# One wait of GpSimd fewer: the last sum of a row no longer follows VectorE's row work

### What does this kernel compute?

```python
def step(carry, x_row):
    inp = x_row + carry
    out = relu(conv_row(inp) + bias)      # conv along the row: 9 taps, 128 -> 128 channels
    return (out, out)
_, outs = scan(step, 0, rows_of(group_norm(x)))
x = x + outs
```

### Which lines change?

GpSimd no longer waits for `ends_ready`. It waits for `positive` alone.

```diff
-            def final(c, n, other, steps):
+            def final(c, n):
                 pool.wait_ge(positive_ready[c], n + 1)
-                pool.wait_ge(ends_ready[other], steps)
                 nc.gpsimd.tensor_tensor(x_row(c, n), positive[c][:, :, :], x_row(c, n),
                                         ALU.add).then_inc(row_final[c], 1)
 
             for c, n in TURNS:
-                final(c, n, c, min(n + 2, STEPS))
+                final(c, n)
```

### What does the profiler show before the change?

The page is one execution under the profiler, slowest core; times in us unless marked ns, Lnnn a source line. Parts: engine busy times, 40 slices in busy tenths (PEclk is TensorE's granted clock), DMA queues, the critical chain, the costliest instruction groups (busy, mean ns, idle before and its releaser), DMA issues.

```text
span 2364.3 us, 27200 instructions
## 1 busy us (share of the span) xinstructions
PE 2098.2 (89%) x8686; PEld 1640.9 (69%) x8686; DVE 2185.1 (92%) x3669; ACT 1200.6 (51%) x1858; POOL 545.8 (23%) x295
## 2 busy tenths in 40 slices
PE   1659999889999999988999999988999999999986
PEld 0447777667777777767777777776777777777764
DVE  4769999999999999999999999999999999999994
ACT  5545888533335788753334588853333333333320
POOL 0012222222222222222222222222222222222221
PEclk9879999999999999999999999999999999999998
DMA  9645566442334476533233476633233332333321
GB/s 364 219 156 167 202 242 216 164 144 96 103 106 154 167 253 214 208 127 130 87 122 124 148 246 211 221 123 118 84 126 100 110 125 84 125 105 105 105 84 42
DMA packets 218542, 356.24 MB, mean 151 GB/s; under 512 B 5280, under 2 KB 201888, under 8 KB 218400
## 3 DMA queue, kind: packets, MB, share of 16 engines
q1 hardware_dynamic: 218400, 354.51, 44.2%
HBM read 236.52 MB, written 117.96 MB: 150 GB/s over the span
## 4 chain that ended last, share of the span: by engine, by line
DVE 78%; issue 13%; PE 5%; DMA 2%; DVEq 1%; ACT 1%; POOLq 0%; POOL 0%; SPq 0%; ACTq 0%
DVE e L574 15%; DVE q L563 12%; DVE f L572 11%; DVE y L550 11%; DVE streams L582 8%; DVE streams L579 5%; DVE part L539 5%; DVE part L534 4%; DVE part L538 2%; DVE streams L577 2%; PE ends_ps L297 1%; PE one_ps L297 1%; DMA stat_in<-in_x 1%; PE minus_ps L297 1%; DVE y L544 1%
## 5 line engine op out<-in xcount | busy, mean ns | idle before, releaser
L288 POOL TENSOR_TENSOR xr<-positive,xr 128x800 f32<-128x800 f32 x288 | 544.4, 1890 | 1812.4 <-DVE streams L582 1614.1
L297 PE MATMUL ends_ps<-streams,w 128*128 128x272 f32 x3456 | 841.0, 393 | 12.1 <-DVE y L550 12.1
L297 PEld LDWEIGHTS ends_ps<-streams,w 128*128 128x128 f32 x3456 | 653.8, 189 | 153.4 <-issue 14.5
L297 PE MATMUL one_ps<-streams,w 128*128 128x272 f32 x1728 | 488.0, 420 | 147.5 <-DVE streams L577 147.3
L376 ACT ACTIVATE plus_one<-one_ps,bias_col 128x272 f32<-128x272 f32 x288 | 139.0, 483 | 774.9 <-PE one_ps L297 774.9
L297 PEld LDWEIGHTS one_ps<-streams,w 128*128 128x128 f32 x1728 | 313.7, 194 | 307.3 <-DVE streams L577 256.1
L297 PE MATMUL minus_ps<-streams,w 128*128 128x272 f32 x1728 | 455.8, 401 | 0.0
L297 PE MATMUL two_ps<-e,w 128*128 128x272 f32 x1728 | 443.5, 392 | 0.0
L366 ACT ACTIVATE xn<-xr,norm 128x300 f32<-128x300 f32 x768 | 423.9, 623 | 16.5 <-DMA xr<-in_x 13.8
L383 ACT ACTIVATE positive<-y 128x800 f32<-128x800 f32 x288 | 250.8, 871 | 332.0 <-DVE y L550 332.0
L297 PEld LDWEIGHTS minus_ps<-streams,w 128*128 128x128 f32 x1728 | 337.0, 195 | 75.1
(11 more groups left out here) (54 smaller groups left out, 688.5 us busy)
## 6 DMA issues: line engine op xcount, KB each, us to landing
stat_in<-in_x SPq DMA_DIRECT2D x128, 900.0 KB, 6.9
xr<-in_x SPq DMA_DIRECT2D x96, 1200.0 KB, 9.9
out<-xr SPq DMA_DIRECT2D x96, 1200.0 KB, 6.1
xn<-in_taps SPq DMA_DIRECT2D x1, 576.0 KB, 10.5
bias_col<-in_bias SPq DMA_DIRECT2D x1, 0.5 KB, 11.7
```

What stands on the lines that cost most here:

```text
L288: nc.gpsimd.tensor_tensor(x_row(c, n), positive[c][:, :, :], x_row(c, n), ALU.add).then_inc(row_final[c], 1)
L297: return nc.tensor.matmul(bank, weight, moving, start=start, stop=stop, skip_group_check=True)
```

### How long did it take before?

| | |
|---|---|
| time, median of 2 runs | 2362.8 us (2361.48 to 2364.11) |
| profiled execution: time / span | 2366.43 us / 2364.3 us |
| VectorE (DVE) busy | 2185.1 us, 92% |
| TensorE (PE) busy | 2098.2 us, 89% |
| ScalarE (ACT) busy | 1200.6 us, 51% |
| GpSimd (POOL) busy | 545.8 us, 23% |
| granted TensorE clock, mean | 0.979 |

### What was predicted before the run?

The prediction took VectorE to bound the kernel. It summed 2362.8 + 452 (holds of `f`) - 28 (statistics) = 2787 us, with 23 us more if `q` delays the sum, and put the time at 2795 us, range 2730 to 2850 us.

### What happened to the run time?

New time over old: 1.1547, so slower.

Without the wait the kernel takes 2730.05 us (median of 2 runs, 2729.04 to 2731.05), against 2362.8 us before. It is slower by 367 us. The ratio taken over the recorded runs is 1.1547, with a 95% interval of 1.1519 to 1.1575 (the two medians alone give 1.1554). The profiled execution has a span of 2727.3 us, 363.0 us more than before. The file is two lines shorter, so that `f` is now L570 (it was L572), `e` L572, the last operation of the row L580, and GpSimd's sum L286.

The account below looks back on a forecast made before the run.

Parts of the forecast that it names:

- VectorE bounds the kernel: Over the whole kernel: VectorE holds 78% of the chain that ended last, and GpSimd has no share of it.
- an earlier sum gains nothing of itself: GpSimd's sum, off the chain: starting at about 1506.36 us gains nothing; what counts is what it meets on VectorE.
- `f` would be the operation held: VectorE's SBUF-to-SBUF TENSOR_TENSOR, starting 0.22 us into the 1.89 us sum, would be held until it is done, once a turn.
- nothing absorbs the hold: VectorE has hardly any idle time in a turn, so everything behind `f` is delayed too: 452 us in all.
- the small statistics get back 28 us: In six later sets of statistics, three held operations each would no longer run beside the sum: 18 x 1.57 = 28 us.
- The term of 288 turns at 1.57 us: Hold of `f` in every turn, sized from an eight-element operation taking 1.74 us instead of 0.17 us: 452 us.
- the 0.08 us for `q` on top: If `q` keeps GpSimd out until it ends at 1506.44 us, the sum starts 0.08 us later, adding 23 us.
- The way to the other side: GpSimd waits through VectorE's SBUF operations, the sum still runs after L582, time about 2363 us; chance of within 2%: 0.06.

### Why was the prediction right in its mechanism and too high in its size?

The main cause of the slowdown is that GpSimd's sum, which now starts 0.28 us ahead of VectorE's operation `f`, holds `f` until it is done: `f` took 0.957 us on average before the change and 2.286 us after it, which adds 382.8 us, of a span that grew by 363.0 us. That the sum itself does it, and not the missing wait, is shown by a kernel in which GpSimd did a memset of 1.81 us at the same moment instead: `f` was back at 0.974 us, and the time at 2339.16 us. The sum and `f` each read two inputs from SBUF, and the memset reads nothing. That the reading is what counts fits every run, but it wasn't separated from the other differences between a sum and a memset.

- **That VectorE bounds the kernel, and that an earlier sum gains nothing of itself.** Right: VectorE had 78% of the chain that ended last before and 82% after, GpSimd none in either.
- **That `f` would be the operation held, until the sum is over.** Right, in 262 of 288 turns. The pattern was in the trace before: an eight-element operation of VectorE took 1.74 us instead of 0.17 us and ended 0.02 us after GpSimd's sum. With the sum cut to half of the row, `f` fell to 1.53 us and the kernel took 2506.01 us.
- **That nothing absorbs the hold.** Right: the growth of `f`, of `e` and of the operation behind it (L575 after), less what the statistics got back, makes 362.8 us, and the span grew by 363.0 us.
- **That the small statistics get back 28 us.** Right: 28.5 us over the two traces.
- **The term of 288 turns at 1.57 us, and the 0.08 us for `q` on top.** This was mis-sized, and it is the step that failed. It put 452 us on the holds, or 475 us with the part for `q` in full, and the forecast of 2795 us lies between the two; the holds came to 391 us (382.8 + 4.4 + 4.1). `f` lost 1.46 us when it was held, and not 1.57 to 1.65 us: the sum started 0.08 us after `positive` and not 0.14 us, it lasted 1.89 us and not 1.93 us, as beside the eight-element operation, and `q`, VectorE's operation ahead of `f`, didn't keep the sum out, but ended 0.14 us into it. And 12 of the 288 turns held nothing, 11 of them at the two ends of the kernel, where a chain runs (nearly) without the other and the sum started only when `f` and the operations behind it were over. So the time came out at 2730.05 us and not at 2795 us: 367 us slower, where 432 us were forecast. That is the very edge of the range of 2730 to 2850 us, and the ratio over the recorded runs, 1.1547, which makes 2728 us of 2362.8 us, lies just below it. The range reached too far above and not far enough below.
- **The way to the other side, that GpSimd waits through VectorE's whole row and nothing changes.** It exists, but in one turn of 288: there the sum took 5.10 us and ended 1.75 us after the last operation of the row. In a kernel whose sum waited for `e` of the next row, instead of for the row's last operation, GpSimd had to get in without a gap on VectorE, and did in 267 of 288 turns: the last operation but one (L579 before) took 2.00 us on average instead of 0.45 us, and the kernel 2771.99 us.

### What carries over to other kernels?

A wait that looks superfluous for the data can be there for the schedule. Before removing one ahead of an operation on GpSimd, see what runs on VectorE in the stretch to which that operation moves: if the GpSimd operation reads SBUF, as the sum does, and those on VectorE have two inputs in SBUF, the second one waits until the first is all but done, and where VectorE is the bound that is paid in full. The place for such a sum is beside the operations of VectorE that read PSUM; and such a hold is found in the profile by an operation's mean duration, compared over two kernels, not in idle time.

### What did the runs show of the hardware that was not expected?

- The exclusion works both ways: in a turn of the changed kernel in which `f` was first, the sum's record was stretched, 2.31 us instead of 1.89 us, and it ended 1.77 us after `f`.
- A waiting GpSimd mostly got in at the next boundary between two VectorE operations, also where there was no gap, but not always: in one turn of the changed kernel, and in 10 of 288 where the sum waited for `e` of the next row, it waited through several operations. What decides this stays open.
- The place decides more than how early the sum is: with the sum released by `e` of the next row, later than by `positive` alone and earlier than in the kernel before, the kernel was slower (2771.99 us) than with no wait at all (2730.05 us).
- A memset of 2048 elements on GpSimd, 1.81 us long, cost `f` 0.02 us (0.974 us on average, 0.957 us before).
